# High parts of the landed tiles on GpSimd, and projections made in two halves in the first and the last group of a cross-attention

**Profiler page.** One profiled execution on the slowest core, in us unless ns is written; L12 is line 12 of the kernel. 1 busy time (PEld: TensorE's weight loads), 2 busy tenths in 40 slices (PEclk: granted clock), 3 DMA queues, 4 the chain that ended last, 5 costly groups with the idle time before them and its releaser, 6 DMA issues.

```text
span 1882.7 us, 28845 instructions
## 1 busy us (share of the span) xinstructions
PE 1851.0 (98%) x8863; PEld 1528.0 (81%) x8863; DVE 1573.8 (84%) x3386; ACT 1160.6 (62%) x2461; POOL 1041.9 (55%) x1108
## 2 busy tenths in 40 slices
PE   9999999989999999999999999999999999999998
PEld 8888888768888888888888888888888877678887
DVE  6676666789898998999889898998989999858887
ACT  5444555567777676777767777777777766622221
POOL 2322234146567775665666565565666666736773
PEclk9999999999999999999999999999999999999999
DMA  5777787875858777585785957667486776412121
GB/s 224 274 290 278 282 305 277 319 251 184 262 167 299 227 248 231 150 268 168 236 268 165 303 151 254 209 194 238 147 267 208 229 235 197 142 67 86 59 81 67
DMA packets 200920, 400.39 MB, mean 213 GB/s; under 512 B 18112, under 2 KB 82112, under 8 KB 198592
## 3 DMA queue, kind: packets, MB, share of 16 engines
q1 hardware_dynamic: 164720, 329.08, 53.2%
q10 hardware_dynamic: 36048, 69.48, 11.2%
HBM read 211.31 MB, written 88.08 MB: 159 GB/s over the span
## 4 chain that ended last, share of the span: by engine, by line
PE 89%; DVE 6%; POOL 2%; DMA 2%; ACT 1%; issue 1%; ACTq 0%; POOLq 0%; DVEq 0%
PE a_proj L1407 17%; PE a_turned L1407 16%; PE a_av L1446 11%; PE a_score L1420 11%; PE a_proj L48 9%; PE a_proj L1832 5%; PE a_av L1832 5%; PE a_score L48 3%; PE a_av L48 3%; PE a_turned L1430 3%; PE a_proj L1430 2%; DVE all_negmax L1224 1%; DVE c_squares L1280 1%; DMA all_second_buffer<-x1T_scratch 1%; PE a_score L1807 1%
## 5 line engine op out<-in xcount | busy, mean ns | idle before, releaser
L1010 POOL TENSOR_SCALAR c_prob<-c_prob,all_rden 128x512 f32<-128x512 f32 x512 | 351.9, 695 | 498.4 <-DVE all_rden L1230 498.3
L1090 ACT ACTIVATE c_prob<-a_score,all_negmax 128x512 f32<-128x512 f32 x512 | 347.7, 684 | 196.6 <-DVE all_negmax L1224 193.5
L1224 DVE TENSOR_REDUCE all_negmax<-a_score 128x1 f32<-128x512 f32 x512 | 328.9, 684 | 97.4 <-PE a_score L1420 97.3
L1017 POOL TENSOR_TENSOR c_landing<-c_landing,c_flip_hi 128x512 fp32r<-128x512 f32 x250 | 317.8, 1292 | 4.0 <-ACT c_flip_hi L1140 4.0
L1280 DVE STREAM_TRANSPOSE c_squares<-c_prob 128x256 f32<-128x256 f32 x500 | 291.8, 622 | 3.3 <-POOL c_prob L1010 3.1
L1420 PE MATMUL a_score<-c_ks,c_qs 128*128 128x512 f32 x1024 | 278.2, 393 | 9.5 <-ACT c_prob L1090 9.4
L1420 PEld LDWEIGHTS a_score<-c_ks,c_qs 128*128 128x128 f32 x1024 | 190.6, 188 | 55.1 <-issue 9.4
L1446 PE MATMUL a_av<-c_pt,c_vs 128*128 128x512 f32 x512 | 159.4, 393 | 0.0
L343 POOL TENSOR_SCALAR s_prob<-s_prob,s_rden 128x512 f32<-128x512 f32 x32 | 22.2, 693 | 228.3 <-DVE s_rden L515 228.3
L1140 ACT CAST c_flip_hi<-c_landing 128x512 fp32r<-128x512 f32 x250 | 143.3, 625 | 1.7 <-issue 1.6
L1407 PE MATMUL a_proj<-all_third_buffer,all_first_buffer 128*128 128x512 f32 x564 | 141.8, 400 | 0.6 <-DVE c_ks L1249 0.6
(11 more groups left out here) (230 smaller groups left out, 4023.3 us busy)
## 6 DMA issues: line engine op xcount, KB each, us to landing
c_landing<-c_squares SPq DMA_DIRECT2D x500, 128.0 KB, 2.7
c_wk<-wk_scratch SPq DMA_DIRECT2D x64, 512.0 KB, 3.7
c_wq<-wq_scratch SPq DMA_DIRECT2D x64, 512.0 KB, 4.6
c_ks<-c_ks SPq DMA_DIRECT2D x128, 256.0 KB, 3.6
all_first_buffer<-ctxT_scratch ACTq DMA_DIRECT2D x60, 512.0 KB, 8.1
all_second_buffer<-x1T_scratch ACTq DMA_DIRECT2D x60, 512.0 KB, 6.9
ctxT_scratch<-s_csp SPq DMA_DIRECT2D x8, 2048.0 KB, 7.4
c_y<-y_steps_scratch SPq DMA_DIRECT2D x16, 1024.0 KB, 5.6
```

The lines of the kernel that those rows point to most:

```text
L1010: nc.gpsimd.tensor_scalar(prob[:, n % 2, i, :], prob[:, n % 2, i, :], rden[:, n % 2, i:i + 1], 1.0, ALU.mult, ALU.mult).then_inc(p_ready, 1)
L1017: nc.gpsimd.tensor_tensor(whole, as_f32(whole), by_square(as_f32(flip_hi_part[:, k, :])), ALU.subtract).then_inc(flip_lo, 1)
L1090: nc.scalar.activation(prob[:, n % 2, i, :], spsum[:, i % 2, :], ACT.Exp, bias=negmax[:, n % 2, i:i + 1], scale=1.0, accum_out=den[:, n % ...
L1224: nc.vector.tensor_reduce(negmax[:, n % 2, i:i + 1], spsum[:, i % 2, :], AX.X, ALU.max, negate=True).then_inc(smax, 1)
```

**Timings so far.**

| | before |
|---|---|
| time, median of 3 runs | 1884.81 us |
| profiled execution | 1884.64 us, span 1882.7 us |
| TensorE (PE) matmuls busy | 1851.0 us, 98% |
| VectorE (DVE) busy | 1573.8 us, 84% |
| ScalarE (ACT) busy | 1160.6 us, 62% |
| GpSimd (POOL) busy | 1041.9 us, 55% |
| granted TensorE clock, mean | 0.996 |

**Reference program.**

```python
def _L0_xattn_ref(Q, K, V, Wq, bq, Wk, bk, Wv, bv, Wo, bo):
    q = (Q @ Wq + bq).reshape(b, len_q, H, DIM_K).transpose(0, 2, 1, 3)   # H = 16, DIM_K = 64
    k = (K @ Wk + bk).reshape(b, K.shape[1], H, DIM_K).transpose(0, 2, 1, 3)
    v = (V @ Wv + bv).reshape(b, V.shape[1], H, DIM_V).transpose(0, 2, 1, 3)
    scale = 1.0 / np.sqrt(b).astype(np.float32)
    att = jnp.einsum('bhqd,bhkd->bhqk', q * scale, k)
    att = jax.nn.softmax(att, axis=-1)
    out = jnp.einsum('bhqk,bhkd->bhqd', att, v)
    out = out.transpose(0, 2, 1, 3).reshape(b, len_q, H * DIM_V)
    return out @ Wo + bo

x = _layernorm(x + _L0_attn_ref(x, L0_attn_W), axis=-1)
x = _layernorm(x + _L0_xattn_ref(x, ctx_1024, ctx_1024, ...), axis=-1)
x = _layernorm(x + _L0_ffn_ref(x, L0_ffn_cond, ...), axis=-1)
```

**Change tried.** ScalarE's copy into `flip_hi` becomes a `tensor_scalar` on GpSimd, ahead of GpSimd's own subtractions for the same head. In group 0 the projections stand at other steps, and the third Q is made half at step 4 and half at step 5; in the last group V3 is made in halves at steps 1 and 2, and O1, O2 and O3 at steps 8 to 13. The four scales of the second norm move from the end of the last group but one to steps 5, 9, 11 and 13 of the last; the four first biases move behind all of GpSimd's groups, and `pool_gate` comes one step earlier. TensorE makes the last two value tiles and the first three quarters of O0 and O1 of the last group ahead of the gate instead of behind it.

```diff
-    FIRST = ["V2", "K2", "Q2", "V3", "", "", "K3", "", "Q3", ""] + NEXT
-    LAST = ["Q1", "K2", "Q2", "V3", "", "O0", "K3", "Q3", "", "O1", "", "O2", "", "O3", "", ""]
+    FIRST = ["V2", "K2", "", "V3", "", "Q2", "K3", "Q3", "", ""] + NEXT
+    LAST = ["Q1", "", "V3", "K2", "Q2", "O0", "K3", "Q3", "", "O1", "", "O2", "", "O3", "", ""]
+    HALVED = {0: (5,), GROUPS - 1: (2, 9, 11, 13)}
...
+    def begun(g, step):
+        return SCHEDULE[g][step + 1] if step + 1 in HALVED.get(g, ()) else None
...
+    def flip_hi_tile(g, n, k):
+        head = HH * g + n
+        pool.wait_ge(landed[head % 2], 16 * SQUARES * LANDINGS[head])
+        wait(pool, av_mm, T * (head - 1) + TURNED + k + 1)
+        pool.sem_inc(held.passed, 1)
+        nc.gpsimd.tensor_scalar(by_square(flip_hi_part[:, k, :]), as_f32(landing[:, head % 2, :, k, :]), 1.0, 1.0,
+                                ALU.mult, ALU.mult).then_inc(flip_hi, 1)
...
@@ pool_group
             if landed_head(g, step):
+                for k in range(FLIPPED):
+                    flip_hi_tile(*landed_head(g, step), k)
                 for k in range(FLIPPED):
                     flip_lo_tile(*landed_head(g, step), k)
...
-            if g == GROUPS - 1 and step == 10:
+            if g == GROUPS - 1 and step == 9:
                 pool.wait_ge(proj_mm, made("K", g, 3))
                 me.after.pool_gate()
...
-            if g == GROUPS - 1 and step in (9, 11, 13, 14):
-                if step == 9:
-                    pool.wait_ge(av_mm, TILES * g)
-                me.after.pool_first_bias((9, 11, 13, 14).index(step))
...
@@ gpsimd_all
         for j in (PAIRS - 2, PAIRS - 1):
             split_out(GROUPS - 1, j)
+        for i in range(T):
+            me.after.pool_first_bias(i)
...
-    def flip_hi_tile(g, n, k):
-        head = HH * g + n
-        act.wait_ge(landed[head % 2], 16 * SQUARES * LANDINGS[head])
-        wait(act, av_mm, T * (head - 1) + TURNED + k + 1)
-        nc.scalar.copy(by_square(flip_hi_part[:, k, :]), as_f32(landing[:, head % 2, :, k, :])).then_inc(flip_hi, 1)
...
@@ scalar_group
-            if landed_head(g, step):
-                for k in range(FLIPPED):
-                    flip_hi_tile(*landed_head(g, step), k)
...
@@ norm_first
-        norm2.scale(nc, x2, x2, {12: [0], 13: [1, 2], 15: [3]}.get(step, []))
+    def norm_last(step):
+        held.norm2.scale(nc, held.x2[:, 0, :, :], held.x2[:, 0, :, :], {5: [0], 9: [1], 11: [2], 13: [3]}.get(step, []))
...
@@ tensor_group
-            if item:
-                project(item)
-                for tile in tiles:
-                    scores(*tile)
-            elif tiles:
-                scores(*tiles[0])
-                scores(*tiles[1])
+            if begun(g, step):
+                project(begun(g, step), range(K // 2))
+            elif item:
+                project(item, range(K // 2, K) if step in HALVED.get(g, ()) else range(K))
+            for tile in tiles:
+                scores(*tile)
...
@@ tensor_all
+        for item, t in zip(EPILOGUE[:2], range(TILES - FLIPPED, TILES)):
+            values(GROUPS - 1, t)
+            project(item, range(K - 1))
         pe.wait_ge(p_exp, TILES * GROUPS)
         me.after.gate(0, 0)
-        for t in range(TILES - FLIPPED, TILES):
-            values(GROUPS - 1, t)
-        for item in EPILOGUE[:2]:
-            project(item, range(K - 1))
         for item in EPILOGUE[:2]:
             project(item, [K - 1])
```

More of the change, by code:

```diff
@@ L825, in cross_attention @@
         for step, item in enumerate(steps):
-            users += ([item] if item else []) + [("T", *tile) for tile in turned_in(g, step)]
+            half = begun(g, step)
+            users += [half] if half else [item] if item and step not in HALVED.get(g, ()) else []
+            users += [("T", *tile) for tile in turned_in(g, step)]
             if g == GROUPS - 1 and step >= STEPS - 2:
@@ L1324, in vector_group @@
                 norm_first(step)
+            if last:
+                norm_last(step)
             if last and step == STEPS - 2:
```

**Estimate beforehand.** The prediction took TensorE to bound the kernel. From 1884.8 us it subtracted 12.5 us of gains and added 6 us of losses, giving about 1878.5 us, with a range of 1868 to 1888 us.

**Outcome.** The changed kernel took 1908.28 us (median of 4 runs, 1905.68 to 1910.13) against 1885.69 us before on the same chips (median of 4 runs): 22.6 us slower. The profiled execution took 1905.68 us, with a span of 1903.9 us.

The account below looks back on a forecast made before the run.

Parts of the forecast that it names:

- The gains: First group, last two groups and the seam behind them, where TensorE waits: together 12 to 13 us won, 12.5 in the sum.
- GpSimd's 498.4 us of waiting: Middle groups: GpSimd's idle time takes 250 moved operations, some 160 us, and hides them; load from 61% to about 75%.
- about 6 us would be lost in all: Groups 2, 3, 14 and 15: odd steps also carrying weight splits, residual adds or output splits are over full.
- The other side: GpSimd's delay reaches TensorE at two odd steps of each of 16 groups, 22 us, about 1894 us; slower had chance 0.22.
- 3.5 forecast: First group: half projections fill empty steps, a wait for the next context stays; about 3.5 us won.
- 2 forecast: Last group but one, VectorE busy 47.42 of 50 us: the scales that leave it are worth about 2 us.
- 4 forecast: Last group: projections made in halves win about 4 us, as VectorE binds soon again.
- 3 forecast: Ahead of the gate: value and O matmuls fill a 2.7 us wait; with the clock kept, about 3 us won.
- TensorE is busy for all 300 us from 1000 to 1300 us: Middle: TensorE bounds the kernel, busy all 300.00 us at full clock, so nothing ScalarE sheds there can shorten anything.

**Why the prediction was wrong.**

The prediction was 1878.5 us, in a range of 1868 to 1888 us; measured were 1908.28 us. The direction was wrong, and one step turned it: the prediction put the loss of the middle groups at nothing, because GpSimd's idle time would hide the moved work there. They lost some 1.4 us each. The gains were also put too high, at 12.5 us for 6.6 us measured. (Its terms add up to 1878.3 us, which it gave as about 1878.5 us.)

- **The main cause.** Each landed pair (two tiles of a head that VectorE has transposed, brought back by DMA) is split for TensorE. GpSimd now makes its two high parts, 1.2 us, ahead of its two subtractions, and TensorE reads the pair right behind them. With that alone changed the kernel took 1914.2 us against 1884.03 us, 30.2 us more. With the same 150.8 us spent on GpSimd as mere extra operations, while ScalarE still made the high parts, it took 1913.05 us. So it is GpSimd's time in its own order, not the hand-over and not ScalarE. The rest of the change gained 6.6 us, which leaves 23.6 us, and the whole measured 22.6 us.
- **That GpSimd's 498.4 us of waiting would take up the moved operations and hide them in the middle: failed.** The waiting is real, but it stands ahead of the probability tiles, which can't be scaled until VectorE has their reciprocals. Behind them GpSimd's row was full up to TensorE's need, with 1.0, 0.8 and 0.9 us to spare at steps 2, 4 and 14, three of the four with an output split in that row as well; at the fourth, step 12, it was 1.7 us, and elsewhere 3.3 us or more. The 1.2 us didn't fit into these three: in every plain group (4 to 13) they became 0.35, 0.55 and 0.45 us longer, 1.4 us a group. Placing two of the four splits behind the landed pair, with no instruction fewer, brought the changed kernel down from a ratio of 1.0123 to 1.0063, and a plain group from 81.7 to 80.9 us. The mean load of GpSimd, 73% of 1000 to 1300 us against some 75% forecast, was foreseen well and told nothing.
- **That about 6 us would be lost in all, in groups 2, 3, 14 and 15: the right places, but too few and too little.** Groups 2 and 3 alone lost 6.6 us in the two traces, with weight splits in GpSimd's row in steps 7 to 10 as well. Groups 14 and 15 took 2.9 and 4.4 us longer than in the kernel with the high parts put back on ScalarE and the rest as changed, of which 3.2 us came back behind them. The ten plain groups lost 12.5 us against the kernel before and group 1 3.0 us (1.7 us of it in two steps with late inputs from memory), which the sum had at nothing.
- **The other side was named, with too little weight.** The prediction gave 1894 us, from 22 us of loss, for a delay that reaches TensorE at two odd steps of each group. Its price for a plain group, two steps at 1.3 less 0.6 us, is the 1.4 us that was measured, but by luck: it was three steps, with margins of 0.8 to 1.0 us. With the crowded groups on top the loss was 30 us, as the kernel with the high parts moved alone shows.
- **The gains: right in kind, half in size.** Forecast were 12.5 us. With the high parts back on ScalarE and all else changed, the kernel took 1877.48 us, 6.6 us less than before. By its trace against the one before, group 0 gave 1.3 us (3.5 forecast), group 14 2.7 us (2 forecast), group 15 1.7 us (4 forecast), the part behind the last scores, with the gate, 1.4 us (3 forecast). The clock moves such figures from trace to trace: in group 0 it fell to 1.2 GHz twice before (granted 0.83 in 386 to 396 and in 410 to 420 us), once with the high parts put back (0.81 in 405 to 414 us), and not at all in the changed kernel (1.00 from 380 to 430 us). Even so group 0 gave nothing in the changed kernel, 81.5 us against 81.2 us: TensorE came to step 11 some 3 us sooner and then waited 2.9 us for the next group's transposed input from memory.
- **That TensorE is busy for all 300 us from 1000 to 1300 us.** It was true, and it was read as if a full TensorE were safe from GpSimd. An engine that never waits shows that all its inputs come in time, not by how much. The margin stands in the timeline, between the end of the producer and the start of the reader, and nowhere in the busy times.

A fight for memory ports between GpSimd and VectorE can't explain the loss. The Trainium skill, Trainium Architecture — The Big Picture, section What this means for kernel authors, says that on the engines' side only the port pair shared by VectorE and GpSimd contends, as an exclusive lock. The trace shows next to nothing of it: VectorE's two costliest groups, the second also as it was before (first line), with 148 us more work on GpSimd:

```profile
L1280 DVE STREAM_TRANSPOSE c_squares<-c_prob 128x256 f32<-128x256 f32 x500 | 291.8, 622 | 3.3 <-POOL c_prob L1010 3.1
...
L1233 DVE TENSOR_REDUCE all_negmax<-a_score 128x1 f32<-128x512 f32 x512 | 328.8, 684 | 94.0 <-PE a_score L1433 93.9
L1289 DVE STREAM_TRANSPOSE c_squares<-c_prob 128x256 f32<-128x256 f32 x500 | 297.6, 627 | 22.4 <-POOL c_prob L1020 20.6
```

The means were 684 and 622 ns before, and GpSimd's scaling and subtraction kept their 695 and 1293 ns within 1 ns. The 22.4 us of idle time ahead of the transposes (3.3 us before) is GpSimd again: its scaled tiles come later, behind the landed pair.

**What to carry to other kernels.**

Before work is moved to an engine with idle time, see on which side of its critical hand-over the idle time stands: time spent waiting for an input that is itself on schedule can't be used for what comes after that input. Measure the margin at each kind of step, end of producer to start of reader, and compare the added time with the smallest, not with the mean load. And where an engine executes in order, look at what may stand behind the urgent result: here moving two output splits behind it gave back 11 us by the ratios (1.0123 less 1.0063 of 1885 us) with the same work, and leaving the high parts on ScalarE 30 us (1.0123 less 0.9966).

**What the runs showed of the hardware.**

For one input and one output of 128x512 GpSimd was as fast as ScalarE: 620 ns against 625 ns for the same conversion of fp32 to fp32r. With two inputs it took 1293 ns, where VectorE's subtraction of that size took 691 ns. The Trainium skill, GPSIMD Engine Reference, section 4.1, Engine selection, has GpSimd about twice as slow as VectorE for two inputs and near line rate for one. The rows agree on two inputs, with 1.87 times; for one input they show only that GpSimd was no slower than ScalarE. The surprise was elsewhere: an operation of equal length on either engine, with GpSimd idle for 45% of the span before, made a difference of 30 us.
